# A decoder layer on one core: the end stage's sums on TensorE with twelve buffers, and VectorE instructions that span four PSUM banks

### Which function is being tuned?

```python
x = _layernorm(x + _L0_attn_ref(x, Wq, bq, Wk, bk, Wv, bv, Wo, bo), axis=-1)
x = _layernorm(x + _L0_xattn_ref(x, ctx, ctx, in_proj_w, in_proj_b, out_proj_w, out_proj_b, 64), axis=-1)
x = _layernorm(x + _L0_ffn_ref(x, router_weight, ..., shared_down_w), axis=-1)

def _layernorm(x, axis=-1, eps=1e-05):
    m = jnp.mean(x, axis=axis, keepdims=True)
    v = jnp.var(x, axis=axis, keepdims=True)
    return (x - m) / jnp.sqrt(v + eps)

# in _L0_xattn_ref, for each chunk of 64 tokens and each head
scores = jnp.einsum('bnqhd,bnkhd->bnhqk', qh, kh) / np.sqrt(hd)
attn = jax.nn.softmax(scores, axis=-1)

# in _L0_ffn_ref
expert_out = jnp.einsum('tei,ehi->teh', hidden_vals, down_w)
sel = jnp.take_along_axis(expert_out, topk_idx[:, :, None], axis=1)
mixed = (sel * topk_w[:, :, None].astype(sel.dtype)).sum(1)
return mixed + shared
```

### What was edited?

In the first stage the eight PSUM banks become one tensor, and each maximum and each subtraction is one VectorE instruction over four banks, where it was four. The two ScalarE copies behind each pair of transposes become one over two banks, for which the pair's bank order is turned round. In the end stage `base` and three of the four parts are summed in PSUM by TensorE, as products with the identity; VectorE adds the fourth part from PSUM. The first eight groups get `base` on TensorE as well, ahead of the loads' arrival; from the ninth on VectorE adds it. GpSimd keeps only the power. There are twelve load buffers, and the last two tiles are groups of their own (17 groups).

```diff
-STEPS = 8
+STEPS = 12
...
-        bank = [ctx.enter_context(nc.psum_tensor(f"bank{b}", [P, 512], F32)) for b in range(8)]
+        banks = ctx.enter_context(nc.psum_tensor("banks", [P, 8, 512], F32))
+        bank = [banks[:, b, :] for b in range(8)]
...
-        GROUPS = TILES // FT
+        OUTS = [(j, min(FT, TILES - 1 - j)) for j in range(0, TILES - 1, FT)] + [(TILES - 1, 1)]
...
+        def pe_out(e):
+
+            def bases(g):
+                e.matmul(sum_rows(g), ident, base_rows(g), start=True, stop=False)
+
+            e.wait_ge(SEM["ld_base"], 16)
+            e.wait_ge(SEM["a_xbT"], BLOCKS)
+            bases(0)
+            bases(1)
...
+            e.wait_ge(SEM["a_yb"], BLOCKS)
+            bases(6)
+            bases(7)
+            for g in range(len(OUTS)):
+                e.wait_ge(SEM[f"ld_f{g % STEPS}"], 16 * (g // STEPS + 1))
+                after(e, SEM["v_sum"], g - 7)
+                for k in range(TOPK - 1):
+                    m = e.matmul(sum_rows(g), ident, part(g, k), start=k == 0 and g >= 8, stop=k == TOPK - 2)
+                m.then_inc(SEM["p_sum"], 1)
...
             def sums(g):
-                u, n = g % STEPS, g // STEPS + 1
-                e.wait_ge(SEM[f"ld_f{u}"], 16 * n)
-                ch(e.tensor_tensor(flat(f4[u][:, 0, :, :]), flat(f4[u][:, 0, :, :]), flat(f4[u][:, 1, :, :]), ALU.add))
-                e.wait_ge(SEM["g_sum"], g + 1)
-                e.tensor_tensor(flat(f4[u][:, 0, :, :]), flat(f4[u][:, 0, :, :]), flat(f4[u][:, 2, :, :]), ALU.add)\
-                    .then_inc(SEM["v_sum"], 1)
+                u, n = g % STEPS, OUTS[g][1]
+                e.wait_ge(SEM[f"ld_f{u}"], 16 * (g // STEPS + 1))
+                if g >= 8:
+                    ch(e.tensor_tensor(part(g, 3), part(g, 3), base_rows(g), ALU.add))
+                e.wait_ge(SEM["p_sum"], g + 1)
+                e.tensor_tensor(part(g, 3), sum_rows(g), part(g, 3), ALU.add).then_inc(SEM["v_sum"], 1)
...
         def pool_out(e):
-
-            def sums(g):
...
-                e.tensor_tensor(flat(f4[u][:, 2, :, :]), flat(f4[u][:, 2, :, :]), flat(f4[u][:, 3, :, :]), ALU.add)\
-                    .then_inc(SEM["g_own"], 1)
-                e.wait_ge(SEM["g_own"], g + 1)
-                e.tensor_tensor(flat(f4[u][:, 2, :, :]), flat(f4[u][:, 2, :, :]),
-                                flat(base_sb[:, g * FT:(g + 1) * FT, :]), ALU.add).then_inc(SEM["g_sum"], 1)
...
         def vec_mxa(e, i, ch):
             e.wait_ge(SEM["p_s2"], i + 1)
-            for j in range(4):
-                m = e.tensor_reduce(mxa[:, j, :], bank[2 + j][:, 0:0 + 4 * CH]
-                                    .rearrange("p (a b) -> p a b", b=CH), AX.X, ALU.max)
+            m = e.tensor_reduce(mxa[:, :, :], banks[:, 2:6, 0:4 * CH].rearrange("p j (a b) -> p j a b", b=CH), AX.X, ALU.max)
             m.then_inc(SEM["v_mxa"], 1)
...
         def act_pTa(e, i):
             e.wait_ge(SEM["p_pTa"], i + 1)
-            for hf in range(DK):
-                m = e.activation(sha[:, :, :].rearrange("p j x -> p (j x)")[:, hf * 512:(hf + 1) * 512],
-                                 bank[(4, 3)[hf]][:, :], ACT.Copy)
+            m = e.activation(sha[:, :, :].rearrange("p (h j) x -> p h (j x)", h=DK), banks[:, 3:5, :], ACT.Copy)
             m.then_inc(SEM["a_pTa"], 1)
```

More of the change, by code:

```diff
@@ L32 @@
     "a_gb", "a_hg", "a_k", "a_norm", "a_num", "a_pTa", "a_pTb", "a_pr", "a_prT", "a_q", "a_sc", "a_sha", "a_shb",
[L33 to L40, removed]
+    "a_tanh", "a_v", "a_vo", "a_x1", "a_x1T", "a_x2", "a_x2T", "a_xbT", "a_yb", "a_z", "g_frs", "g_iota", "g_pow1",
+    "g_pow2", "g_row", "g_rs1", "g_rs2", "g_xc", "g_xc2", "ld_base", "ld_cT", "ld_const", "ld_qk", "ld_vo", "ld_w",
+    "ld_we", "ld_x", "ld_xT", "p_av1", "p_av2", "p_den", "p_down", "p_gu", "p_hbT", "p_k", "p_out2", "p_pTa",
+    "p_pTb", "p_prT", "p_q", "p_rank", "p_router", "p_s1", "p_s2", "p_setup", "p_sg", "p_shout", "p_spread", "p_su",
+    "p_sum", "p_tab", "p_v", "p_vo", "p_x1T", "p_x2T", "p_xbT", "p_z", "st_base", "st_rowa", "st_rowb", "st_zrow",
+    "v_acc", "v_adr", "v_bk", "v_const", "v_fve", "v_h1", "v_hb", "v_hb1", "v_hbT", "v_hs", "v_idx", "v_idx1",
+    "v_key", "v_msel", "v_mx", "v_mxa", "v_mxb", "v_nblk", "v_nmr", "v_o", "v_onehot", "v_own", "v_r", "v_rden",
+    "v_rep", "v_route", "v_setup", "v_sha", "v_shb", "v_sum", "v_tab", "v_ve1", "v_ve2", "v_zrow",
     *(f"{n}{u}" for n in ("ld_f", "st_out") for u in range(STEPS)),
@@ L418, in pe_pTa @@
                 for j in range(4):
-                    m = transpose(e, bank[(4, 3)[hf]][:, j * P:(j + 1) * P],
+                    m = transpose(e, bank[(3, 4)[hf]][:, j * P:(j + 1) * P],
                                   sha[:, j, hf * P:(hf + 1) * P])
@@ L430, in pe_pTb @@
                 for j in range(4):
-                    m = transpose(e, bank[(1, 0)[hf]][:, j * P:(j + 1) * P],
+                    m = transpose(e, bank[(0, 1)[hf]][:, j * P:(j + 1) * P],
                                   shb[:, j, hf * P:(hf + 1) * P])
@@ L597, in pe_down, with part, base_rows, sum_rows @@
                      start=True, stop=True).then_inc(SEM["p_down"], 1)
-        GROUPS = TILES // FT
+        OUTS = [(j, min(FT, TILES - 1 - j)) for j in range(0, TILES - 1, FT)] + [(TILES - 1, 1)]
         def flat(a):
             return a.rearrange("p t d -> p (t d)")
+        def part(g, k):
+            return flat(f4[g % STEPS][:, k, 0:OUTS[g][1], :])
+        def base_rows(g):
+            j, n = OUTS[g]
+            return flat(base_sb[:, j:j + n, :])
+        def sum_rows(g):
+            return bank[g % 8][:, 0:OUTS[g][1] * D]
         def sync_out(e):
@@ L607, in sync_out @@
                 e.wait_ge(SEM[f"st_y{a}"], 16 * ((BLOCKS - 1 - a) // YS + 1))
-            for g in range(GROUPS):
+            for g, (j, n) in enumerate(OUTS):
                 u = g % STEPS
                 after(e, SEM[f"st_out{u}"], 16 * (g // STEPS))
-                e.dma_start(f4[u][:, :, :, :],
-                            y[0:TOPK * N, :].rearrange("(k p j) d -> p k j d", k=TOPK, p=P)
-                            [:, :, g * FT:(g + 1) * FT, :]).then_inc(SEM[f"ld_f{u}"], 16)
+                e.dma_start(f4[u][:, :, 0:n, :],
+                            y[0:TOPK * N, :].rearrange("(k p j) d -> p k j d", k=TOPK, p=P)[:, :, j:j + n, :])\
+                    .then_inc(SEM[f"ld_f{u}"], 16)
@@ new lines, in pe_out @@
+        def pe_out(e):
[5 more added lines that the diff above has]
+            bases(1)
+            e.wait_ge(SEM["v_hb"], BLOCKS)
+            bases(2)
+            bases(3)
+            e.wait_ge(SEM["v_hbT"], BLOCKS)
+            bases(4)
+            bases(5)
+            e.wait_ge(SEM["a_yb"], BLOCKS)
[7 more added lines that the diff above has]
+                m.then_inc(SEM["p_sum"], 1)
@@ L624, in sums @@
+                e.wait_ge(SEM[f"ld_f{u}"], 16 * (g // STEPS + 1))
[3 more added lines that the diff above has]
+                e.tensor_tensor(part(g, 3), sum_rows(g), part(g, 3), ALU.add).then_inc(SEM["v_sum"], 1)
                 e.wait_ge(SEM["v_sum"], g + 1)
-                for t in range(FT):
-                    m = e.bn_stats(fst[u][:, t, :], f4[u][:, 0, t, :])
+                for t in range(n):
+                    m = e.bn_stats(fst[u][:, t, :], f4[u][:, 3, t, :])
@@ L627, in sums @@
                 ch(m)
-                for t in range(FT):
+                for t in range(n):
                     m = e.bn_aggr(fag[u][:, t, :], fst[u][:, t, :])
                 ch(m)
-                e.tensor_scalar(fve[u][:, :], fag[u][:, :, 1], LN_EPS, None, ALU.add).then_inc(SEM["v_fve"], 1)
+                e.tensor_scalar(fve[u][:, 0:n], fag[u][:, 0:n, 1], LN_EPS, None, ALU.add).then_inc(SEM["v_fve"], 1)
             def means(g):
-                u, n = g % STEPS, g // STEPS + 1
+                u, n = g % STEPS, OUTS[g][1]
@@ L635, in means @@
                 e.wait_ge(SEM["g_frs"], g + 1)
-                e.scalar_tensor_tensor(fnmr[u][:, :], fag[u][:, :, 0], -1.0, frs[u][:, :], ALU.mult, ALU.mult)\
+                e.scalar_tensor_tensor(fnmr[u][:, 0:n], fag[u][:, 0:n, 0], -1.0, frs[u][:, 0:n], ALU.mult, ALU.mult)\
                     .then_inc(SEM["v_nmr"], 1)
-            for g in range(GROUPS + 1):
-                if g < GROUPS:
-                    sums(g)
+            for g in range(len(OUTS)):
+                sums(g)
                 if g > 0:
@@ L643, in vec_out @@
                     means(g - 1)
+            means(len(OUTS) - 1)
         def pool_out(e):
-            def sums(g):
[L648 to L651, removed]
-                e.tensor_tensor(flat(f4[u][:, 2, :, :]), flat(f4[u][:, 2, :, :]), flat(f4[u][:, 3, :, :]), ALU.add)\
-                    .then_inc(SEM["g_own"], 1)
-                e.wait_ge(SEM["g_own"], g + 1)
-                e.tensor_tensor(flat(f4[u][:, 2, :, :]), flat(f4[u][:, 2, :, :]),
-                                flat(base_sb[:, g * FT:(g + 1) * FT, :]), ALU.add).then_inc(SEM["g_sum"], 1)
```

(34 more changed lines are left out.)

### What does the profiler show before the change?

One profiled execution on the slowest core, in us unless ns is written; L12 is line 12 of the kernel. 1 busy time (PEld: TensorE's weight loads), 2 busy tenths in 40 slices (PEclk: granted clock), 3 DMA queues, 4 the chain that ended last, 5 costly groups with the idle time before them and its releaser, 6 DMA issues.

```text
span 877.5 us, 23667 instructions
## 1 busy us (share of the span) xinstructions
PE 747.4 (85%) x7763; PEld 636.9 (73%) x7763; DVE 577.0 (66%) x2311; ACT 462.7 (53%) x1182; POOL 450.8 (51%) x532
## 2 busy tenths in 40 slices
PE   7788999999999999999998567799999999994000
PEld 6567888888888888888887445688888888883000
DVE  2255688887888878887888663455555555552897
ACT  1455557656666556656664103466666666663122
POOL 0210245555464645464465662456565656554996
PEclk9999999999999999999999867999999999998555
DMA  6472213243323423242321125755555555544994
GB/s 221 123 174 78 80 70 127 74 140 99 109 78 136 128 92 118 84 140 93 116 97 63 68 103 175 283 168 160 159 171 163 165 156 169 158 144 143 391 338 144
DMA packets 69112, 125.06 MB, mean 143 GB/s; under 512 B 9634, under 2 KB 42274, under 8 KB 68739
## 3 DMA queue, kind: packets, MB, share of 16 engines
q1 hardware_dynamic: 50866, 81.60, 30.6%
q0 software_dynamic: 13776, 37.77, 11.9%
q10 hardware_dynamic: 4352, 4.20, 1.4%
HBM read 73.16 MB, written 50.36 MB: 141 GB/s over the span
## 4 chain that ended last, share of the span: by engine, by line
PE 78%; DVE 8%; issue 4%; POOL 4%; DMA 4%; ACT 2%; SPq 0%; ACTq 0%; POOLq 0%; DVEq 0%
PE bank L583 15%; PE bank L273 11%; PE bank L596 7%; PE bank L392 4%; PE bank L380 3%; PE bank L353 3%; PE bank L313 3%; PE bank L334 3%; PE bank L370 3%; PE bank L325 3%; PE bank L486 3%; PE bank L528 3%; DVE w_expert_tile L620 3%; PE bank L517 3%; PE bank L540 3%
## 5 line engine op out<-in xcount | busy, mean ns | idle before, releaser
L1423 POOL DMA_INDIRECT y<-yb_tile,idcol_tile x159 | 152.4, 958 | 123.0 <-ACT yb_tile L932 120.7
L583 PE MATMUL bank<-w_expert_tile,xbT_tile 128*128 x636 | 165.0, 382 | 4.8 <-ACT xbT_tile L766 4.8
L1251 DVE COPY hbT_tile<-bank 128x128 f32<-128x128 f32 x159 | 46.4, 292 | 116.4 <-PE bank L273 116.4
L583 PEld LDWEIGHTS bank<-w_expert_tile,xbT_tile 128*128 128x128 f32 x636 | 109.4, 192 | 13.7 <-issue 5.3
L1390 POOL DMA_INDIRECT routed<-row_tile,idx_tile x64 | 63.1, 986 | 86.2 <-PE bank L409 66.8
L932 ACT ACTIVATE yb_tile<-bank,rowsb_tile 128x256 f32<-128x256 f32 x159 | 75.2, 473 | 48.6 <-PE bank L596 41.6
L596 PE MATMUL bank<-w_expert_tile,hbT_tile 128*128 x318 | 95.3, 382 | 0.0
L1358 POOL TENSOR_TENSOR rs_tile<-ve_tile,half_neg_tile 128x2 f32<-128x2 f32 x16 | 11.4, 715 | 140.5 <-DVE ve_tile L1030 140.5
L1397 POOL DMA_INDIRECT routed<-row_tile,idx_tile x64 | 65.8, 1028 | 17.7 <-issue 17.7
L926 ACT ACTIVATE gb_tile<-bank 128x128 f32<-128x128 f32 x159 | 44.1, 277 | 54.7 <-PE bank L583 54.7
L766 ACT ACTIVATE xbT_tile<-bank 128x256 f32<-128x256 f32 x159 | 59.7, 375 | 24.9 <-PE bank L273 24.7
(11 more groups left out here) (203 smaller groups left out, 1849.6 us busy)
## 6 DMA issues: line engine op xcount, KB each, us to landing
rowsb_tile<-routed SPq DMA_DIRECT2D x159, 129.0 KB, 2.2
w_expert_tile<-y SPq DMA_DIRECT2D x16, 1024.0 KB, 7.9
w_expert_tile<-w_expert SPq DMA_DIRECT2D x16, 768.0 KB, 6.0
cT_tile<-ctxT SPq DMA_DIRECT2D x16, 384.0 KB, 3.6
routed<-zrow_tile SPq DMA_DIRECT2D x1, 4128.0 KB, 22.8
xT_tile<-xT SPq DMA_DIRECT2D x16, 256.0 KB, 3.3
x_sb_tile<-x SPq DMA_DIRECT2D x16, 256.0 KB, 3.6
base<-acc_sb_tile SPq DMA_DIRECT2D x16, 256.0 KB
```

The lines of the kernel that those rows point to most:

```text
L583: m = e.matmul(bank[2 + u % 2][:, 0:2 * EI], xbT[u % 2][:, k * P:(k + 1) * P], w_flat[:, bass.ds(w + k * D, D)], start=k == 0, stop=k == D ...
L1251: e.tensor_copy(hbT[u % 2][:, :], bank[4 + u % 2][:, 0:EI]).then_inc(SEM["v_hbT"], 1)
L1423: e.indirect_dma_start(y, bass.IndirectOffsetOnAxis(ap=idcol[n % ROWS][:, :], axis=0), yb[n % YS][:, :], None).then_inc(SEM[f"st_y{n % YS} ...
```

### How long did it take before?

| | |
|---|---|
| median of 3 runs | 878.64 us (878.13 to 881.65) |
| profiled execution, its time | 879.45 us |
| its span | 877.5 us |
| PE busy | 747.4 us (85%) |
| DVE busy | 577.0 us (66%) |
| ACT busy | 462.7 us (53%) |
| POOL busy | 450.8 us (51%) |

### What was expected?

The prediction took the end stage's loads as the bound: landed by 859.1, plus 7.5 us behind them gives 866.6, less 1.5 from the drain 865, plus 1 from span to timed runs 866 us, range 860 to 873.

### Faster or slower?

Run time went down by 1.1%.

The kernel after takes 870.1 us (median of four runs, 868.6 to 873.37), beside 880.14 us for the kernel before (878.13 to 882.46): a ratio of 0.989, 95% interval 0.9849 to 0.9931. The profiled execution is the slowest of the four, with a span of 871.2 us; the other three spans are 866.5, 867.8 and 868.1 us.

A forecast was written before the change was run, and what follows sets the result against it.

The forecast's parts named there:

- three terms of its sum: End stage: remaining loads 48.5 us after 810.64, to 859.1; 7.5 us behind them; timed runs 1 us above the span.
- The end stage is bound by DVE: End stage before: VectorE sets the pace, fourteen groups at 3.67 us each from 816.77 to 868.16.
- So neither sets the pace; the loads do: End stage after: VectorE needs some 40 us, TensorE 42 us at full clock, so the loads set the pace.
- Twelve buffers should keep that rate: End stage loads: twelve buffers keep the DMA at the 390 GB/s seen while eight loads stand in the queue.
- 1.5 us from the drain: Pipeline drain: wide VectorE instructions take 1.28 us instead of 1.64; four such stages give about 1.5 us, once.
- From the last scatter to the last load: End stage: first 1 MB lands at 810.64, the remaining 15.7 MB take 48.5 us, ending at 859.1.
- Behind the last load: End of the kernel: 7.5 us for a single tile with one add less, where 9.3 us ran before.
- The last term: Step from span to measured time: the timed runs lie 1 us above the span, 865 to 866 us.
- The strongest way to the other side: End stage: TensorE's clock stays at half, it needs 84 us, ending near 902 us; chance of any slower result 0.06.

### Why was the prediction right, and where it was not?

The prediction gave 866 us with a range of 860 to 873; 870.1 us were measured. That the end stage would become as fast as its loads was right, and the gain was made there. Two of its steps were wrong, the engine that it took to set the old pace and the gain from the wide instructions, and three terms of its sum were mis-sized.

**The main cause.** The end stage before was paced by GpSimd, which ran two 512-wide adds and a power for each group of two tiles, back to back, at 3.74 us a group. The change takes the two adds away from it and hands the sums to TensorE, which had idled; then the loads set the pace, at 3.27 us a group. The end stage falls from 72.6 to 63.7 us, 8.9 us, beside 10.0 us between the medians. With the new end stage alone, and the first stage untouched, the kernel took 869.98 us against 878.86 us, a ratio of 0.9904 (0.9872 to 0.9936), and its end stage 63.3 us. With the end stage as before and only the wide instructions of the first stage it took 879.0 us, a ratio of 0.9993 (0.9966 to 1.0021).

**"The end stage is bound by DVE": wrong.** The chain of waits ran through VectorE, whose first add took 1.69 us in it and 0.70 us alone, and the prediction took the difference for a cost on VectorE's side of the path. It was mostly waiting for GpSimd. With VectorE's second add left out, 0.7 us a group, the pace went from 3.74 to only 3.70 us, VectorE idled 1.23 us a group, and GpSimd still had no gap. Undisturbed, GpSimd's three instructions take 1.26 + 1.26 + 0.70 = 3.2 us (each at its shortest in the trace before and in the one without that add); the other half microsecond is what it loses beside a VectorE add with two SBUF inputs: in the kernel before on its power (1.15 us instead of 0.70), without VectorE's second add on its own second add, which VectorE's add then precedes (1.73 us instead of 1.27). The Trainium skill, page "SBUF — State Buffer", section "SBUF: two separate sides", says that of a VectorE instruction with two SBUF inputs and a GpSimd instruction that reads SBUF, the one that starts first locks a shared pair of ports for its whole length, and the other blocks. The traces agree: where GpSimd's add starts 0.05 us earlier, VectorE's is the stretched one and ends 0.54 us after it; where VectorE's starts 0.07 us earlier, GpSimd's is. That the wrong engine did no harm to the forecast was luck: the change takes work from both, and for a change that unburdened VectorE alone it would have. One rival within this cause stays open: undisturbed, GpSimd's 3.2 us would about keep up with the loads' 3.27 us, so ending the clash alone, with the adds left on GpSimd, might have given much of the gain; that was not tried, nor was taking GpSimd's adds away without giving them to TensorE.

**"So neither sets the pace; the loads do": right.** TensorE waited some 0.4 us for the load of each group, and the DMA engines stood at a full share at 386 to 403 GB/s. With a quarter of the loads left out, and all sums kept, TensorE ran 43.18 us without a wait and the end stage fell from 63.7 to 56.8 us. The prediction's sizes hold there: 42 us for TensorE, and 2.7 us a group for VectorE from the ninth on, which measured 2.66. So the margin is narrow: the loads' 3.27 us a group stand above TensorE's 2.58 and VectorE's 2.66 us.

**"Twelve buffers should keep that rate": eight keep it too.** The lower rate late in the end stage before, 331 GB/s from 836 to 861, needed both the slow sums, which freed buffers late, and the eight buffers. With eight buffers and the new sums the DMA moved 401 GB/s from 841 to 851, the kernel took 869.29 us and its end stage 63.6 us. With twelve and the old sums the DMA moved 399 GB/s from 826 to 851 as well, but the kernel took 878.92 us (ratio 1.0019, 0.9999 to 1.0038) and its end stage still 72.4 us. A better rate alone gained nothing.

**"1.5 us from the drain": not there.** The prediction took the four steps of maxima and subtractions, each on four banks, at 1.64 us when narrow, four times one instruction's 0.41 us, though it had a measured 1.40 us for four in hand. Narrow ones in a row overlap by some 0.08 us each, so the four steps took 5.29 us in the last round (467.24 to 472.53) and 4.53 us when wide (467.63 to 472.16), 0.76 us less. Instructions in time on VectorE, in the kernel before:

```profile
467.24 1.40 DVE L1048 TENSOR_REDUCE mxa_tile<-bank 128x4 f32<-128x256 f32 x4
...
472.53 0.75 DVE L1201 SCALAR_TENSOR_TENSOR acc_sb_tile<-bank,x_tile 128x256 f32<-128x256 f32 x2
...
484.31 0.41 DVE L1193 TENSOR_REDUCE row_tile<-mine_tile 128x8 f32<-128x256 f32 x1
```

And in the kernel after:

```profile
467.63 1.21 DVE L1063 TENSOR_REDUCE mxa_tile<-banks 128x16 f32<-128x1024 f32 x1
...
472.16 0.74 DVE L1209 SCALAR_TENSOR_TENSOR acc_sb_tile<-banks,x_tile 128x256 f32<-128x256 f32 x2
...
484.84 0.41 DVE L1201 TENSOR_REDUCE row_tile<-mine_tile 128x8 f32<-128x256 f32 x1
```

By the instruction that releases the next scatter nothing is left: it starts 17.07 us behind the first maximum before (467.24 to 484.31) and 17.21 us after (467.63 to 484.84). Part of it went to small VectorE instructions in between, two of which took 0.56 and 0.71 us there instead of 0.23 and 0.42. In the steady state TensorE is busy 24.00 us of the stretch from 280 to 304 in both traces; VectorE's busy time there falls from 19.41 to 18.64 us, and TensorE, which never idles, doesn't wait for it. The Trainium skill, page "VectorE: DVE Perf Modes", section "The TRN2 errata", gives a VectorE instruction that reads PSUM a fixed number of cycles beside a number that grows with its width; the traces agree in kind, with 1.21 us for 1,024 elements and 0.41 us for 256. But overlapped in a row, from start to start, four narrow ones take 1.32 us and a wide one 1.13 us, so little of the fixed cost was there to save.

Nor does the trace's 2.6 us of delay ahead of the end stage belong to the wide instructions. Over the eight traces the last scatter lands at 804.87, 806.00, 802.84 and 808.21 us with the narrow instructions, and at 807.51, 804.85, 803.73 and 802.29 us with the wide ones: 5 us of spread in either set, with means 0.9 us apart.

**The sizes in the end stage.** From the last scatter to the last load the prediction allowed 54.2 us (804.87 to 859.1). In the kernel after the DMA's full share ends at about 860, 52.5 us behind the last scatter. Behind the last load it allowed 7.5 us; 11.2 us passed (860 to 871.2). It had counted one tile. But the last full group landed at 857.87 and the two single tiles right behind it, so TensorE worked to 863.35 and VectorE, which takes the groups one after the other, to 867.1. Those two misses, -1.7 and +3.7 us, are the difference between the 61.7 us that were forecast for the end stage and the 63.7 us measured. The last term was short as well: the prediction put the timed runs 1 us above the span, taking the median of the runs (878.64 us) beside the span of another execution (877.5 us). In one and the same execution the time lies 1.95 us above the span before (879.45 us) and 2.2 us above it after (873.37 and 871.2 us). So 2.0 us of the end stage, 1.5 of the drain and 1.0 of this term were missed, 4.5 us, and the median came out 4.1 us above the forecast.

**The strongest way to the other side did not come about.** It was TensorE at half clock for the whole end stage, 902 us. After an idle stretch from 809.55 to 813.27 the granted clock did fall to half, 0.50 from 814 to 816, but under back-to-back products it was at 1.00 again from 817 on, within the first group, as early as the prediction thought or earlier. It stayed there though TensorE then waited 0.4 us in each group.

### What carries over to other kernels?

When two engines are both busy without a gap and one's instruction is stretched while the other's runs, the chain of waits may name the wrong one: shorten one engine's work and see whether the pace moves, or whether that engine now idles. An engine that idles in a stage, here TensorE, can take sums off engines that get in each other's way, if its work for a group stays below the time of the group's loads. Widening the instructions of an engine that nobody waited for saved busy time only, and more buffers in front of slow consumers saved nothing.

### What was not expected of the hardware?

Where VectorE and GpSimd get in each other's way, the instruction that waits counts as busy, and even the smallest can be stretched: VectorE's 128x2 sum took 0.74 us instead of 0.17 us, and GpSimd's 128x2 power 1.15 us instead of 0.70 us. Leaving out one VectorE add shifted the stretch to other instructions and hardly changed the pace (3.74 and 3.70 us). In the kernel after, GpSimd's power took 0.69 us in most of the first groups and 1.13 us once VectorE added `base` from SBUF beside it.

In the kernel after the loads were held up at their issue: with many loads in the queue, one issue took up to 4.9 us on SyncE (0.4 us for the first) and a load landed 16.5 us after it in the median, while the DMA kept 386 to 403 GB/s, with stores from another queue between the loads.
